# Computing the first eight channels' factors ahead of the rest, the low-rank product behind the first impulse response, and ten repeated transposes ahead of the convolution

## The chip, the cores and the metric

One core of one Trainium2 chip runs the whole program. The metric is the device time of one execution in microseconds (us); lower is better. PE is the matrix engine TensorE, DVE is VectorE, ACT is ScalarE, POOL is GpSimd, SP is SyncE, which here only issues DMAs.

## The reference, cut to what matters

The input `x` has 64 samples, 32 channels and 512 positions, in fp32 (4 MB). Four layers are applied one after another, each added to its input:

```python
# layer 0: a long convolution; its impulse response K comes from complex exponentials
dt = exp(log_dt); A = -exp(log_A_real) + 1j * A_imag; dtA = A * dt[:, None]
Ct = Cc * (exp(dtA) - 1.0) / A
K = 2.0 * einsum('hn,hnl->hl', Ct, exp(dtA[:, :, None] * arange(512))).real     # 32 channels x 512
y = irfft(rfft(x, 1024) * rfft(K, 1024))[..., :512] + x * D[:, None]
x = x + y * (arange(512) < length0[:, None])
# layer 1: masked mean over time, a 5-tap filter over channels, a sigmoid gate
x = x + x * sigmoid(conv5(masked_mean(x, length1)))[:, :, None]
# layer 2: weights rounded to a codebook of 64 codes, plus a low-rank part
delta = lora_B @ lora_A * 0.5
w_eff = codebook_of((weight + delta) / scale) * scale + delta
x = x + x @ w_eff.T
# layer 3: for each sample one of 16 matrices of 32 x 32 that mixes channels
x = x + einsum('bct,bcd->bdt', x, weights[condition])
```

## The kernel before

The instruction streams of the five engines are written out by hand, and each engine runs its own stream strictly in that order. Semaphores are the only link between them. So a step that waits holds up everything written behind it on its engine.

**Parameters and factors.** DVE computes the exponentials and, on 32 partitions, the coefficients, and hands them to PE in three portions (`params` 1, 2 and 3) that PE transposes to one column for each channel. DVE then builds two factors for each of 32 channels: the phases of 16 blocks of 32 positions (`tU`, `fU`, "U") and the phases within a block (`tV`, `fV`, "V"). ACT takes their sines; DVE builds magnitudes by repeated doubling (`magV`, `magU`, from squares that ACT makes) and multiplies all of it. Only this last multiplication is split, by `FACTOR_PARTS = ((0, 8), (8, 32))`; its end is counted in `kfac`.

**Impulse response.** `impulse_response(k)` on PE multiplies the two factors of the channels of `K_PARTS = ((0, 8), (8, 16), (16, 32))`. ACT copies the result out (`kernels_out(k)`) and writes it to a buffer in DRAM, `kpad`. SP reads it back with a step of one element from one partition to the next, so that each partition holds a shifted copy (`hank`, three slots, one pair of channels each), and ACT reverses it into `toep` (the turn of a pair).

**x.** Sixteen groups of `x` (256 KB each) arrive by SP's DMAs. PE transposes each into a bank of `psC` (four banks) and ACT copies it to `xT` (`x_evac(g)`).

**The convolution.** `for i in range(NPAIR)`, 16 pairs of channels: PE multiplies `toep` of the pair with `xT` into one of four `psC` banks, and waits for `conv_used` of the pair four earlier. DVE merges the result into `xT` under a mask (`merge(i)`), ACT makes the rounded part `x_hi` (`upper(i)`) four pairs later, POOL multiplies by the mask of layer 1 (`mtmp`) and DVE sums that (`mean_part`). In front of pairs 11 to 14 PE transposes the effective weights (`weff_transposes`).

**The weights.** The low-rank product: PE transposes `lb`, ACT halves it (`lbT`), PE makes four tiles (`delta(t)`), ACT copies them (`delta_evac(t)`). DVE adds them to `w_in` (`raw`), scales (`normalise`), and finds the codes: for three slots, ACT makes a mask (`beyond(j, t)`, after `below_ready`, two tiles of it in each of pairs 0 to 5) and DVE overlays the code under it (`overlay(j, t)`) on `quant`, which POOL has filled with the lowest code. Then come `weff(t)` and, behind `weff`, POOL's masks of the 16 pairs.

**The rest** (layers 1 to 3 on the merged `xT`) is one dense run of PE after the convolution; the change does not touch it.

SP's queue in its order: small loads, 16 groups of `x`, `w_in` (1 MB), lengths, taps, the zeros of `kpad`, then the reads of `hank` (the first three at once, each later one when the slot has been turned). ACT's queue carries the small parameter loads, `lb`, `la` and the writes of `kpad`. With pair 6 SP waits for `sel_eye` of POOL and writes `wsel` to DRAM; with pair 9 it reads it back in four DMAs.

Of the kernel before, what the change touches and what calls it, by code (L numbers as in the profile page):

```python
# [5 lines left out]
ALU = mybir.AluOpType  # L6
# [19 lines left out]
UPPER_LAG = 4  # L26
MATRICES = 10
# [3 lines left out]
def cond_resid_kernel(nc, x, len_conv, len_gate, codebook, cond, log_dt, C, log_A_real, A_imag, D, conv_w,  # L31
# [16 lines left out]
    with ExitStack() as ctx:  # L48
# [100 lines left out]
        with nc.sbuf_tensor("toep", [P, NSLOT, 2, L], F32) as toep:  # L149
# [24 lines left out]
            "abs_done ab_sq coef_chain pow_chain magV_chain magU_chain first_hank sinV_in sinU_in sin_done kfac kfac_v k_done ksb_ready scale_ready raw_ready "  # L174
            "lbT_done lbT_sb delta_done delta_sb dlt_ready sel_in sel_written sel_loaded "
            "xt_done slot_ready slot_done turned_first turned conv_done conv_used "
            "nrm_sb init codes_ready weff wT_done mt_hi_sb mt_lo_sb masks own_ready len_sb below_ready beyond overlaid slots_sb masked mean_part warm sel_eye shifts_ready g_hi_ready g_lo_ready hi_ready lo_ready ymean gsum_ready gmean_ready taps_ready chan gate_th gated y_hi_sb o_sb_act "
# [47 lines left out]
        def _(sp):  # L225
# [5 lines left out]
            sp.dma_start(w_in[:, :, :], weight.rearrange("(t p) i -> p t i", p=P)).then_inc(S["in_w"], 16)  # L231
# [40 lines left out]
        def _(pool):  # L272
            n = [0]

            def link(ins):
# [22 lines left out]
            pool.wait_ge(S["init"], 1)  # L298
            g.tensor_copy(quant[:, :, :].rearrange("p t (g k) -> p (t g) k", k=P), scodes[:, 0, :].unsqueeze(2).to_broadcast([P, 16, P])
                          ).then_inc(S["init"], 1)  # L300


            pool.wait_ge(in_x[NG - 1], 16)
            pool.wait_ge(S["in_cond"], 16)
            g.indirect_dma_start(wsel[:, :], None, cond_W.rearrange("k c d -> k (c d)"),
                                 bass.IndirectOffsetOnAxis(ap=condi[:, 0:1].bitcast(U32), axis=0)).then_inc(S["sel_in"], 16)


# [6 lines left out]
            last.then_inc(S["masks"], 1)  # L315

# [23 lines left out]
        def _(act):  # L340
# [47 lines left out]
            a.activation(pm[:, 13, :], pm[:, 6, :], ACT.Square).then_inc(S["trig_done"], 1)  # L388
            x_evac(1)
# [8 lines left out]
            act.wait_ge(S["sinU_in"], 1)  # L398
            a.activation(fU[:, 0, :, :], fU[:, 1, :, :], ACT.Abs).then_inc(S["abs_done"], 1)
            square(3)  # L400
            act.wait_ge(S["abs_done"], 1)
            a.activation(sU[:, 0, :, :], fU[:, 0, :, :], ACT.Sin, bias=quarter_rad[:, 0:1], scale=-TWO_PI).then_inc(S["sin_done"], 1)
            square(4)
            a.activation(sU[:, 1, :, :], fU[:, 1, :, :], ACT.Sin, scale=-TWO_PI).then_inc(S["sin_done"], 1)
# [23 lines left out]
            for k in range(len(K_PARTS)):  # L428
                kernels_out(k)
# [705 lines left out]
```

## Time and profile before

| what | value |
|---|---|
| time, median of 3 runs | 149.24 us (147.57 to 150.99) |
| the profiled execution: its time | 147.62 us |
| the profiled execution: its span, first to last instruction | 145.1 us |
| PE busy | 128.1 us, 88% |
| DVE busy | 104.3 us, 72% |
| ACT busy | 70.9 us, 49% |
| POOL busy | 34.1 us, 23% |

The time is the span and some 2.5 us around it. Busy shares are means over stages that differ; the first 39 us, ahead of the convolution, and the 16 pairs are the stages in which the change acts.

### The profile page before, as it was taken

The page shows a single profiled execution, that of the slowest core. Times are in us where ns is not written, and L with a number is a line of the kernel's source. Part 1 is how long each engine was busy: PE and PEld are TensorE (multiplying, and loading weights), DVE is VectorE, ACT ScalarE, POOL GpSimd, SP SyncE. Part 2 cuts the span into 40 slices and gives each one's busy share as a digit, 9 for nine tenths or more (in the row PEclk, how much of TensorE's full clock was granted, in tenths as well). Part 3 has the DMA queues.
Part 4 walks back from the last instruction along what each step waited for, and adds up shares of the span by engine and source line. Part 5 has one row for each costly group of instructions (what it writes and reads, how often), then busy time and mean ns, then how long its engine had stood idle before and what let it go on. Part 6 is the DMA issues. An engine that isn't in the chain of part 4 may idle for free.

```text
span 145.1 us, 2111 instructions
## 1 busy us (share of the span) xinstructions
PE 128.1 (88%) x705; PEld 107.7 (74%) x705; DVE 104.3 (72%) x247; ACT 70.9 (49%) x124; POOL 34.1 (23%) x49
## 2 busy tenths in 40 slices
PE   0369879996299999999999899999999999999991
PEld 0346725485199999999999788888888888888891
DVE  5899993699866888785555899959655555573351
ACT  0467797363499997597896430052211111111131
POOL 7150089200800000999454420000000000000000
PEclk9999995569857999999999999999999999999999
DMA  1899952001998968795400000000121211133313
GB/s 16 263 333 388 388 176 72 0 5 36 294 288 262 298 198 215 237 315 194 151 0 0 2 0 5 0 0 0 57 88 72 77 72 72 72 145 145 145 72 145
DMA packets 14379, 19.22 MB, mean 132 GB/s; under 512 B 5410, under 2 KB 5474, under 8 KB 14370
## 3 DMA queue, kind: packets, MB, share of 16 engines
q1 hardware_dynamic: 12416, 18.49, 37.9%
q10 hardware_dynamic: 1874, 0.35, 1.4%
q0 software_dynamic: 80, 0.26, 0.5%
q8 instruction: 5, 0.08, 0.2%
q14 instruction: 4, 0.03, 0.1%
HBM read 14.56 MB, written 4.54 MB: 132 GB/s over the span
## 4 chain that ended last, share of the span: by engine, by line
PE 80%; DVE 7%; DMA 6%; ACT 3%; issue 1%; SPq 1%
PE psC L1027 28%; PE psC L1039 10%; PE psC L1042 10%; PE psC L1047 10%; PE psC L944 4%; PE psX L937 4%; DMA hank<-kpad 2%; DMA cb<-in_condB_codebook_dram 2%; DVE tp L520 2%; DVE pm L520 2%; PE psX L1063 1%; PE psX L1061 1%; PE psX L1060 1%; DMA kpad<-ksb 1%; DVE ex L520 1%
## 5 line engine op out<-in xcount | busy, mean ns | idle before, releaser
L1027 PE MATMUL psC<-xT,toep 128*128 128x256 f32 (+1 forms) x248 | 41.0, 329 | 3.6 <-ACT toep L472 3.6
L1027 PEld LDWEIGHTS psC<-xT,toep 128*128 128x128 f32 x248 | 38.8, 203 | 5.7 <-issue 3.8
L501 ACT ACTIVATE y_hi<-psC,gate 128x512 fp32r<-128x512 f32 (+1 forms) x16 | 10.3, 662 | 31.8 <-PE psC L1047 12.1
L906 DVE SCALAR_TENSOR_TENSOR y_lo<-psC,gate,y_hi 128x512 fp32r<-128x512 f32 (+1 forms) x16 | 11.5, 716 | 18.2 <-ACT y_hi L501 18.2
L1039 PE MATMUL psC<-mt_hi,x_hi 128*128 128x512 f32 (+1 forms) x64 | 21.8, 382 | 0.7 <-ACT x_hi L441 0.7
L1042 PE MATMUL psC<-mt_lo,x_hi 128*128 128x512 f32 (+1 forms) x64 | 21.9, 381 | 0.0
L944 PE MATMUL psC<-ident,xrows 128*128 128x128 f32 x64 | 15.2, 416 | 7.2 <-DMA xrows<-in_x_dram 7.2
L944 PEld LDWEIGHTS psC<-ident,xrows 128*128 128x128 f32 x64 | 12.3, 218 | 11.0 <-issue 9.1
L778 DVE COPY_PREDICATED xT<-keep,psC 128x512 f32<-128x512 int32 x15 | 10.9, 727 | 9.3 <-PE psC L1027 9.3
L476 ACT COPY toep<-hank 128x1024 f32<-128x1024 f32 x15 | 15.6, 1040 | 3.2 <-PE psC L1027 2.3
L1047 PE MATMUL psC<-mt_hi,x_lo 128*128 128x512 f32 (+1 forms) x64 | 16.1, 378 | 0.0
L1039 PEld LDWEIGHTS psC<-mt_hi,x_hi 128*128 128x128 f32 x64 | 11.9, 188 | 3.3 <-ACT x_hi L441 0.9
L334 POOL TENSOR_TENSOR fU<-xT,mask 128x512 f32<-128x512 f32 x8 | 9.2, 1168 | 21.7 <-DVE quant L834 18.4
L1042 PEld LDWEIGHTS psC<-mt_lo,x_hi 128*128 128x128 f32 x64 | 11.9, 188 | 2.5
L1047 PEld LDWEIGHTS psC<-mt_hi,x_lo 128*128 128x128 f32 x64 | 11.5, 188 | 2.3
L840 DVE TENSOR_TENSOR x_lo<-xT,x_hi 128x512 fp32r<-128x512 f32 x16 | 10.8, 680 | 0.0
L356 ACT COPY xT<-psC 128x512 f32<-128x512 f32 x16 | 9.1, 577 | 3.1 <-PE psC L944 3.0
L334 POOL TENSOR_TENSOR tV<-xT,mask 128x512 f32<-128x512 f32 x8 | 9.2, 1165 | 4.5 <-DVE xT L778 3.5
L434 ACT CAST x_hi<-xT 128x512 fp32r<-128x512 f32 x15 | 9.1, 614 | 1.5 <-DVE xT L778 1.5
L800 DVE COPY_PREDICATED quant<-msk,scodes 128x512 f32<-128x512 int32 x12 | 8.2, 744 | 1.5 <-ACT msk L458 1.5
L458 ACT ACTIVATE msk<-nrm,below 128x512 f32<-128x512 f32 x12 | 8.0, 712 | 0.0
L937 PE MATMUL psX<-la,lbT 64*128 64x512 f32 x8 | 6.5, 900 | 1.6 <-ACT lbT L408 1.6
(218 smaller groups left out, 176.9 us busy)
## 6 DMA issues: line engine op xcount, KB each, us to landing
hank<-kpad SPq DMA_DIRECT2D x15, 512.0 KB, 4.8
xrows<-in_x_dram SPq DMA_DIRECT2D x16, 256.0 KB, 5.9
out_dram<-osb SPq DMA_DIRECT2D x8, 256.0 KB, 2.1
out_dram<-quant SPq DMA_DIRECT2D x8, 256.0 KB, 2.0
w_in<-in_L_cond_weight_dram SPq DMA_DIRECT2D x1, 1024.0 KB, 8.1
hank<-kpad SPq DMA_DIRECT2D x2, 256.0 KB, 3.7
wsel_dram<-wsel SPq DMA_DIRECT2D x1, 256.0 KB, 4.6
wrows<-wsel_dram SPq DMA_DIRECT2D x4, 64.0 KB, 3.6
```

Of the source, the lines that this page charges most:

```text
L334: g.tensor_tensor(mtmp[i % 4].rearrange("p (g h b c) -> p c g h b", h=2, b=GB, c=NC), xT[:, :, :, 2 * i:2 * i + 2, :], mask2[:, :, :].rear ...
L476: a.copy(toep[:, i % NSLOT, :, :], hank[:, i % NSLOT, :, ::-1]).then_inc(S["turned"], 1)
L501: a.activation(y_hi[:, g % 4, part], y_bank(g, step)[:, part], ACT.Copy, scale=gate[:, g:g + 1]).then_inc(S["y_hi_sb"], 1)
L778: v.copy_predicated(dst, kp, psC[i % 4][:, :].rearrange("p (h n b) -> p h n b", h=2, b=GB)).then_inc(S["conv_used"], 1)
L840: v.tensor_tensor(x_lo[:, :, g, :, :].rearrange("p c h b -> p c (h b)"), xT[:, :, g, :, :].rearrange("p c h b -> p c (h b)"), x_hi[:, :, g ...
L906: v.scalar_tensor_tensor(y_lo[:, g % 4, part], y_bank(g, step)[:, part], gate[:, g:g + 1], y_hi[:, g % 4, part].bitcast(F32), ALU.mult, AL ...
L937: m.matmul(psX[1 - t % 2][:, :], lbT[:, t * P:(t + 1) * P], la[:, :], start=True, stop=True).then_inc(S["delta_done"], 1)
L944: last = m.transpose(x_banks[g % 4][:, c * P:(c + 1) * P], xrows[:, g, c * P:(c + 1) * P], ident[:, :])
L1027: last = m.matmul(conv_bank(i, j)[:, o:o + n], toep[:, i % NSLOT, j, d * P:(d + 1) * P], xh[:, 0:n // GB, :], start=(d == 0), stop=(d == N ...
L1039: m.matmul(y_bank(g, step)[:, part], rows(x_hi, g, c), mt_hi[:, c, part], start=(c == 0), stop=False)
L1042: m.matmul(y_bank(g, step)[:, part], rows(x_hi, g, c), mt_lo[:, c, part], start=False, stop=False)
L1047: last = m.matmul(y_bank(g, step)[:, part], rows(x_lo, g, c), mt_hi[:, c, part], start=False, stop=(c == NC - 1))
```

## The change

Everything below is in one edit.

- **DVE.** The phases and magnitudes are computed in two parts, for channels 0 to 7 and then for 8 to 31, and the factors of the first part are finished before the second part is begun. The lowest code's scale is moved behind the phases of the second part.
- **PE.** The transposes of groups 5 to 10 stand ahead of the third portion of parameters, groups 11 to 15 behind it. Then come the transposes of `lb`, `impulse_response(0)`, the four `delta(t)`, and ten transposes of the identity into `psX[1]` that nothing reads. `impulse_response(1)` and `(2)` move behind pair 0, the small product for the slots behind pair 1.
- **ACT.** The sines are split in two parts too; `kernels_out(0)` moves ahead of all `delta_evac`, `kernels_out(1)` and `(2)` behind the turns of pairs 1 and 2. ACT, not POOL, fills `quant` with the lowest code, in two copies behind the turns of pairs 0 and 2. `beyond` moves from pairs 0 to 5 to pairs 3 to 8.
- **POOL.** The masks wait for `kfac` 2, and the indirect DMA of `wsel` comes behind them.
- **DMAs.** `lb` and `la` move from ACT's queue to SP's, behind `x`; `w_in` moves behind the read of `hank` for pair 2; the zeros of `kpad` move to ACT's queue.
- **The overlay** of slot 0 on DVE moves behind `merge(0)`, interleaved with merges like the others.

```diff
@@ SP
             for g in range(NG):
                 sp.dma_start(xrows[:, g, :], x_rows[g]).then_inc(in_x[g], 16)
-            sp.dma_start(w_in[:, :, :], weight.rearrange("(t p) i -> p t i", p=P)).then_inc(S["in_w"], 16)
+            sp.dma_start(lb[:, :, :], lora_B.rearrange("(t p) r -> p t r", p=P)).then_inc(S["in_lb"], 16)
+            sp.dma_start(la[:, :], lora_A).then_inc(S["in_la"], 16)
...
-            sp.wait_ge(S["consts"], 1)
-            sp.dma_start(kpad[:, L:PAD], zpad[:, :]).then_inc(S["pad_written"], 16)
...
+                if i == NSLOT - 1:
+                    sp.dma_start(w_in[:, :, :], weight.rearrange("(t p) i -> p t i", p=P)).then_inc(S["in_w"], 16)
@@ POOL
-            pool.wait_ge(S["init"], 1)
-            g.tensor_copy(quant[:, :, :]..., scodes[:, 0, :]...).then_inc(S["init"], 1)
-            pool.wait_ge(in_x[NG - 1], 16)
-            pool.wait_ge(S["in_cond"], 16)
-            g.indirect_dma_start(wsel[:, :], ...)
+            pool.wait_ge(S["kfac"], 2)
             pool.wait_ge(S["in_len"], 32)
             g.tensor_copy(lenf[:, :, :], leni[:, :, :]).then_inc(S["len_sb"], 1)
...
+            pool.wait_ge(S["in_cond"], 16)
+            g.indirect_dma_start(wsel[:, :], ...)
@@ ACT
+            square(4)
+            x_evac(5)
             square(5)
-            x_evac(5)
+            square(6)
+            sines_of_blocks(0)
+            square(7)
+            x_evac(6)
+            sines_within(0)
+            for g in range(7, NG):
+                x_evac(g)
             act.wait_ge(S["lbT_done"], 1)
             a.mul(lbT[:, :], psX[0][0:R, :], 0.5).then_inc(S["lbT_sb"], 1)
+            kernels_out(0)
             delta_evac(0)
+            sines_of_blocks(1)
             delta_evac(1)
             delta_evac(2)
+            sines_within(1)
             delta_evac(3)
-            for k in range(len(K_PARTS)):
-                kernels_out(k)
...
+                if 1 <= i < len(K_PARTS):
+                    kernels_out(i)
+                if i == 0:
+                    lowest_code(0, 2)
+                if i == 2:
+                    lowest_code(2, 4)
-                if i < 2 * FAST_SLOTS:
-                    beyond(i // 2, 2 * (i % 2))
-                    beyond(i // 2, 2 * (i % 2) + 1)
+                if FIRST_CODES <= i < FIRST_CODES + 2 * FAST_SLOTS:      # FIRST_CODES = 3
+                    j, t = divmod(i - FIRST_CODES, 2)
+                    beyond(j, 2 * t)
+                    beyond(j, 2 * t + 1)
@@ DVE
+            factors(0)
+            block_product(1)
+            within_product(1)
+            block_turns(1)
+            within_turns(1)
+            block_phase(1)
+            within_phase(1)
+            v.tensor_scalar(scodes[:, 0, :], scale, cb[:, 0:1], None, ALU.mult).then_inc(S["scodes_ready"], 1)
+            for k in range(4):
+                double(magV_step, magV, k, k, 1)
+                double(magU_step, magU, k, 5 + k, 1)
+            double(magV_step, magV, 4, 4, 1)
+            factors(1)
...
-            dve.wait_ge(S["init"], 2)
-            for t in range(4):
-                overlay(0, t)
             merge(0)
-            for j in range(1, FAST_SLOTS):
+            dve.wait_ge(S["init"], 2)
+            for j in range(FAST_SLOTS):
                 overlay(j, 0)
                 overlay(j, 1)
-                merge(2 * j - 1)
+                merge(2 * j + 1)
                 overlay(j, 2)
                 overlay(j, 3)
-                merge(2 * j)
+                merge(2 * j + 2)
@@ PE
+            for g in range(5, 11):
+                x_transposes(g)
+            pe.wait_ge(S["params"], 3)
+            pe.wait_ge(S["pow_chain"], 1)
+            param_transpose(0, psB[:, 0:H])
+            param_transpose(1, psB[:, H:2 * H]).then_inc(S["params_T"], 1)
+            for g in range(11, NG):
+                x_transposes(g)
             pe.wait_ge(S["in_lb"], 16)
             ...                                            # four transposes of lb
             impulse_response(0)
+            for t in range(4):
+                delta(t)
+            pe.wait_ge(S["delta_sb"], 3)
+            for _ in range(REPEATS):                       # REPEATS = 10
+                m.transpose(psX[1][:, 0:P], ident[:, :], ident[:, :])
...
+                if i == 0:
+                    pe.wait_ge(S["ksb_ready"], 1)
+                    impulse_response(1)
+                    impulse_response(2)
+                if i == 1:
+                    slot_rows()
```

## Rows read from the trace of the kernel before

**Rows 1.** The chain that ended last, in order of time: start us, us, what.
```profile
29.27 2.74 PE psC L944 x12
...
32.76 0.37 ACT ksb L362
33.15 1.55 DMA kpad<-ksb
34.78 3.57 DMA hank<-kpad
...
39.13 29.78 PE psC L1027 x176
...
69.36 2.35 PE psC L1027 x16
```

**Rows 2.** The timeline of DVE: start us, us, instruction, idle time before it.
```profile
8.26 1.88 DVE L520 TENSOR_TENSOR tp<-tp 128x2 f32<-128x2 f32 x1
...
12.68 0.17 DVE L520 COPY par<-psA 128x32 f32<-128x32 f32 x1
...
16.18 1.21 DVE L520 TENSOR_TENSOR tV<-par,ramp 128x1024 f32<-128x1024 f32 x1
...
20.58 0.20 DVE L688 SCALAR_TENSOR_TENSOR pp<-pm 32x64 f32<-32x64 f32 x1
...
26.26 0.22 DVE L520 COPY par<-psB 128x64 f32<-128x64 f32 x1 [3.20 <-PE psB L948]
...
27.76 0.29 DVE L714 TENSOR_TENSOR tU<-fU,magU 128x128 f32<-128x128 f32 x1
```

**Rows 3.** The timeline of POOL, same columns.
```profile
8.24 1.89 POOL L299 COPY quant<-scodes 128x2048 f32<-128x2048 f32 x1 [3.87 <-DVE scodes L592]
...
58.23 2.29 POOL L334 TENSOR_TENSOR fU<-xT,mask 128x512 f32<-128x512 f32 x2 [18.42 <-DVE quant L834]
```

**Rows 4.** The timeline of PE, same columns.
```profile
13.90 3.62 PE L944 MATMUL psC<-ident,xrows 128*128 128x128 f32 x16
19.13 1.09 PE L937 MATMUL psX<-la,lbT 64*128 64x512 f32 x2 [1.61 <-ACT lbT L408]
20.16 0.66 PE L944 MATMUL psC<-ident,xrows 128*128 128x128 f32 x4
...
23.81 2.07 PE L937 MATMUL psX<-la,lbT 64*128 64x512 f32 x2
```

**Rows 5.** Single microseconds: PE, PEld, DVE, ACT, POOL, then PEclk, DMA share, GB/s.
```profile
21.00:22.00 1.00, 1.00 (x3) 0.13 (x3) 1.00 (x5) 1.00 (x3) 0.81 (x3) 0.82 0.02 4
...
31.00:32.00 1.00, 1.00 (x7) 0.68 (x6) 0.97 (x7) 0.59 (x1) 0.00 (x0) 0.56 0.00 0
...
40.00:41.00 1.00, 1.00 (x5) 0.91 (x5) 0.63 (x1) 1.00 (x3) 0.00 (x0) 0.50 1.02 390
...
45.00:46.00 1.00, 1.00 (x8) 1.00 (x7) 1.00 (x2) 1.00 (x2) 0.00 (x0) 0.74 0.91 338
```

**Rows 6.** The timeline of DVE again, the weights' stage.
```profile
33.14 1.22 DVE L735 TENSOR_TENSOR w_in<-w_in,dlt 128x512 f32<-128x512 f32 x2
...
37.43 0.32 DVE L764 TENSOR_SCALAR below<-slots 128x3 f32<-128x3 f32 x1
```

**Rows 7.** The timeline of ACT: the turns of pairs 4, 5 and 10.
```profile
47.34 1.05 ACT L476 COPY toep<-hank 128x1024 f32<-128x1024 f32 x1
48.30 1.33 ACT L458 ACTIVATE msk<-nrm,below 128x512 f32<-128x512 f32 x2
...
50.04 1.04 ACT L476 COPY toep<-hank 128x1024 f32<-128x1024 f32 x1
...
61.84 1.05 ACT L476 COPY toep<-hank 128x1024 f32<-128x1024 f32 x1 [0.89 <-DMA hank<-kpad]
```

**Rows 8.** DMA issues: KB each, median us from issue to landing.
```profile
hank<-kpad SPq DMA_DIRECT2D x15, 512.0 KB, 4.8
...
kpad<-ksb ACTq DMA_DIRECT2D x1, 32.0 KB, 4.9
```

More of the change, by code:

```diff
@@ L26 @@
 UPPER_LAG = 4
+FIRST_CODES = 3
+REPEATS = 10
 MATRICES = 10
@@ L388, in _, with sines_of_blocks, sines_within @@
             a.activation(pm[:, 13, :], pm[:, 6, :], ACT.Square).then_inc(S["trig_done"], 1)
+            def sines_of_blocks(k):
+                h0, h1 = FACTOR_PARTS[k]
+                act.wait_ge(S["sinU_in"], k + 1)
+                a.activation(fU[:, 0, h0:h1, :], fU[:, 1, h0:h1, :], ACT.Abs).then_inc(S["abs_done"], 1)
+                a.activation(sU[:, 1, h0:h1, :], fU[:, 1, h0:h1, :], ACT.Sin, scale=-TWO_PI).then_inc(S["sin_done"], 1)
+                act.wait_ge(S["abs_done"], k + 1)
+                a.activation(sU[:, 0, h0:h1, :], fU[:, 0, h0:h1, :], ACT.Sin, bias=quarter_rad[:, 0:1], scale=-TWO_PI).then_inc(S["sin_done"], 1)
+            def sines_within(k):
+                h0, h1 = FACTOR_PARTS[k]
+                act.wait_ge(S["sinV_in"], k + 1)
+                a.activation(sV[:, h0:h1, :], fV[:, h0:h1, :], ACT.Sin, bias=phase_rad[:, 0:1], scale=-TWO_PI).then_inc(S["sin_done"], 1)
             x_evac(1)
@@ new lines, in block_turns, with block_phase @@
+            def block_turns(k):
+                h0, h1 = FACTOR_PARTS[k]
+                par_step(v.tensor_scalar, fU[:, 1, h0:h1, :], tU[:, h0:h1, :], ROUND, None, ALU.add)
+            def block_phase(k):
+                h0, h1 = FACTOR_PARTS[k]
+                dve.wait_ge(S["par_chain"], n["par_chain"])
+                v.scalar_tensor_tensor(fU[:, 1, h0:h1, :], fU[:, 1, h0:h1, :], ROUND, tU[:, h0:h1, :], ALU.subtract, ALU.subtract
+                                       ).then_inc(S["sinU_in"], 1)
@@ new lines, in within_product, with within_turns, within_phase @@
+            def within_product(k):
+                h0, h1 = FACTOR_PARTS[k]
+                within_step(v.tensor_tensor, tV[:, h0:h1, :], tau[:, h0:h1].unsqueeze(2).to_broadcast([P, h1 - h0, RS]),
+                            ramp[:, 0:RS].unsqueeze(1).to_broadcast([P, h1 - h0, RS]), ALU.mult)
+            def within_turns(k):
+                h0, h1 = FACTOR_PARTS[k]
+                within_step(v.tensor_scalar, fV[:, h0:h1, :], tV[:, h0:h1, :], phase[:, 0:1], ROUND, ALU.add, ALU.add)
+            def within_phase(k):
+                h0, h1 = FACTOR_PARTS[k]
+                dve.wait_ge(S["within_chain"], n["within_chain"])
+                v.scalar_tensor_tensor(fV[:, h0:h1, :], fV[:, h0:h1, :], ROUND, tV[:, h0:h1, :], ALU.subtract, ALU.subtract
+                                       ).then_inc(S["sinV_in"], 1)
@@ new lines, in _, with double, factors @@
+            pows = [par[:, 2, :]] + [sq[:, k, :] for k in range(8)]
+            magV_step, magU_step = chained("magV_chain"), chained("magU_chain")
+            def double(step, mag, k, of, part):
+                w, (h0, h1) = 1 << k, FACTOR_PARTS[part]
+                dve.wait_ge(S["pow_chain"], of + 1)
+                step(v.tensor_tensor, mag[:, h0:h1, w:2 * w], mag[:, h0:h1, 0:w],
+                     pows[of][:, h0:h1].unsqueeze(2).to_broadcast([P, h1 - h0, w]), ALU.mult)
+            def factors(k):
+                h0, h1 = FACTOR_PARTS[k]
+                hs = slice(h0, h1)
+                al = par[:, 0, hs].unsqueeze(2).to_broadcast([P, h1 - h0, AS])
+                be = par[:, 1, hs].unsqueeze(2).to_broadcast([P, h1 - h0, AS])
+                dve.wait_ge(S["par_chain"], n["par_chain"])
+                dve.wait_ge(S["sin_done"], 3 * k + 2)
+                v.tensor_tensor(sU[:, 0, hs, :], sU[:, 0, hs, :], al, ALU.mult)
+                par_step(v.tensor_tensor, sU[:, 1, hs, :], sU[:, 1, hs, :], be, ALU.mult)
+                dve.wait_ge(S["sin_done"], 3 * k + 3)
+                dve.wait_ge(S["magV_chain"], n["magV_chain"])
+                v.tensor_tensor(sV[:, hs, :], sV[:, hs, :], magV[:, hs, :], ALU.mult).then_inc(S["kfac_v"], 1)
+                par_step(v.tensor_tensor, sU[:, 0, hs, :], sU[:, 0, hs, :], sU[:, 1, hs, :], ALU.add)
+                dve.wait_ge(S["magU_chain"], n["magU_chain"])
+                dve.wait_ge(S["par_chain"], n["par_chain"])
+                v.tensor_tensor(tU[:, hs, ::-1], sU[:, 0, hs, :], magU[:, hs, :], ALU.mult).then_inc(S["kfac"], 1)
@@ L671, in _ @@
             coef_step(v.scalar_tensor_tensor, c1G, G, 2.0, two(cin[0:H, :, 1]), ALU.mult, ALU.mult)
[L674 to L683 removed]
+            double(magV_step, magV, 2, 2, 0)
             coefs_so_far()
```

131 lines of the change are left out of this document (36 added, 95 removed).

## The prediction

> **What bounds the kernel now.** I read the chain in order of time first [rows 1]. From 39.13 on it is almost only PE, the pairs and then the dense rest, so up to there the question is why the first pair starts at 39.13. The chain says: groups 13 to 15 of `x` on PE (29.27, 2.74 us), the first impulse response, ACT's copy (32.76), the write of `kpad` (1.55), the read of `hank` (issued 34.78, 3.57), and ACT's turn up to 39.13. From the copy to the first pair this takes 6.4 us, and from the copy to the read's issue 2.0; the change leaves that path alone. What it changes is what stands ahead of the copy. DVE's timeline [rows 2] shows the first eight channels' factors done at 27.76 + 0.29 = 28.05, so PE gets to `impulse_response(0)` 4 us after it could, behind transposes and the low-rank product. And DVE itself waits 3.20 us, to 26.26, for the third portion's transposes, which PE's order keeps behind three `delta`s, although the portion has been ready since 20.58 + 0.20.
>
> **Part 1: DVE up to the factors.** DVE's operation at 8.26 takes 1.88 us where others of its size take under 0.2 [rows 2]; it runs exactly beside POOL's copy into `quant`, 8.24 for 1.89 [rows 3]. I read it as DVE held up by that copy. The copy goes, and the small scale ahead of it: 1.9 us less on DVE. PE's order lets only part of it through, since the first portion is transposed behind groups 0 to 3, and these wait for data. `lb` and `la` no longer run ahead of `x` (256 KB, at the 390 GB/s of [rows 5] 0.7 us). I take `tau` at 11.2 in place of 12.68: 1.5 us.
> From there to the third portion the six large phase operations shrink to a quarter of their elements. The 128x1024 product takes 1.21, a 128x128 one 0.29 [rows 2]. From start to start the six take 4.5 us now and 1.5 in the new size. So the portion is ready at 20.78 - 1.5 - 3.0 = 16.3.
>
> **Part 2: PE.** The third portion's transposes now stand behind group 10. Sixteen transposes take 3.62 at the rate before 17.5, 0.91 a group [rows 4]. Groups 5 to 10 start at about 12.1 and end at 17.6; with the two transposes (0.35) DVE resumes at 17.9 and, by 26.26 to 28.05, is done 1.8 later: 19.7. That is 8.3 earlier, and PE, not DVE, is again later: groups 11 to 15 and `lb` follow. Four transposes at the higher clock take 0.66, of which pitch 0.6 [rows 4]: six such are 3.5, end 21.4; at the lower rate 5.6, end 23.5. The column of the granted clock starts to mean something only late: it shows 1.00 while PE transposes at 0.91 a group, and at 20.16, in the same column, at 0.6. The pace is the better witness: PE was at 1.2 GHz to 17.5 and at 2.4 at 19. It had done nothing but transposes. I take 21.4; the response and its pass take 0.8, so ACT copies at 22.3 (before 32.76), `hank` is issued at 24.4, and the first pair can start at 28.8 in place of 39.13: 10.3 us, or 8.2 at the lower rate.
> `lb` transposes now wait for `lb` behind all of `x`; it lands about a microsecond behind group 15, near 19, ahead of 20.8.
>
> **Part 3: what stands between.** PE: four `delta`s, 1.0 each at 2.4 GHz (19.13, two records, 1.09) or 2.07 at 1.2 (23.81) [rows 4], then ten transposes of 0.15 to 0.23. At the high clock they end at 22.4 + 4.2 + 1.5 = 28.1, within the wait for `hank`: free. At the low one at 22.6 + 8.2 + 2.3 = 33.1: 4 us late. ACT: `lbT`, four copies and the second sines fill 22.4 to 27.7, also within. DVE finishes the second factors near 29.1, needed by PE only behind pair 0, near 31.2. POOL's masks, eight small operations, follow; `merge(0)` comes some 10 us later than that.
>
> **Part 4: the pairs.** A pair takes 2.35 us at 2.4 GHz (69.36) [rows 1]. `impulse_response(1)`, `(2)` and the slots' product add 1.8 to PE between pairs 0 and 2; before they lay in the idle stretch. Now `w_in`. It is queued behind 1.5 MB of `hank`: 2.5 MB at 390 GB/s [rows 5] are 6.4, and the first read's 3.57 less the 0.7 of its own 256 KB are 2.9 until they flow [rows 1]: 24.4 + 9.3 = 33.7. DVE needs it for `raw`; from 33.14 to the end of `below` at 37.75 it took 4.6 [rows 6], so `below_ready` comes at 38.3. ACT, at pair 3, waits for it ahead of the turn of pair 4: 1.33 + 1.05 [rows 7], so pair 4 starts at about 40.7. The other gate of pair 4: `kpad`'s second part is written behind pair 0 (copied near 32.3, 1.6 to 4.9 to landing), and SP reads it only then (4.8) [rows 8], so the turn ends between 39.7 and 43.0; I take 41.6. PE alone would reach pair 4 at 28.8 + 1.8 + 9.4 = 40.0.
> From pair 4 to 8 ACT does a turn, two masks and an `upper` each: 50.04 - 47.34 = 2.70 [rows 7], more than PE's 2.35. Before, only pairs 4 and 5 had all three, and PE, late from its slow start, never waited for it. The turns of pairs 5 to 9 start at 43.3, 46.0, 48.7, 51.4 and 54.1; pair 9 starts at 55.1. Pair 10 waits for its read: SP issues it behind the four DMAs of pair 9, and ACT had to wait for it 0.89 before too [rows 7]. Four issues take 2.7; from SP's wait for the turn of pair 7 (49.7) I get issue 52.7, landing 57.6, turn 58.6. So pair 10 ends at 60.9, in place of 39.13 + 29.78 = 68.91 [rows 1]: 8.0 us.
>
> **Part 5: what is late next.** The overlays end with pair 8's masks, near 55.4, `weff` near 59, in time for pair 11's transposes at 60.9. POOL's sixteen masks begin behind `weff` as before (58.23, two take 2.29) [rows 3]: 59 + 18 = 77, and the convolution ends near 74.5, so POOL, which had slack, nearly sets the sums over `xT`. DVE can end them at 79.6; PE wants them some 7.3 behind the convolution's end, at 81.8. Hidden, with 2 us to spare. The dense rest keeps its length.
>
> **The sum** against the profiled execution: 147.62 - 8.0 = 139.6 at the high clock. With the `delta`s at 1.2 GHz pair 0 starts 4 us later, but ACT's pace of 2.70 hides most of it: I get pair 10 at 61.8, 7.1 saved, 140.5. With the transposes of `x` slow too, 6 saved, 141.6. The shown runs have their median 1.6 above the profiled one; I add a part, 0.3, to the middle case: forecast 140.8. The measurement tells about 2% from no change, 3 us.
>
> **How much the clock matters.** The column fell within 21 to 22, behind a stretch with `lbT`'s wait and `delta`s, rose within 31 to 32, when PE had done three groups of transposes without a break, fell again in PE's idle wait for `hank`, and rose only within 45 to 46, six microseconds into the pairs [rows 5]. The slow part of the pairs, 39.1 to 45.6 at half the pace, cost about 3.3 us of PE. If the repeats keep or restore the clock, that is saved; ACT's pace returns only a part.
>
> **Rivals.**
> 1. The clock is not held: no transpose raises it, `delta`s run at 2.07 and the pairs start at 1.2 GHz. Then PE is at `impulse_response(0)` at 23.5, at the pairs at 35.1 (the ten transposes cost 2.3 and give nothing), and loses 3.3 in them: 35.1 + 25.9 + 3.3 + 2.3 = 66.6, 2.3 saved: 145.3. The pace at 20.16 and the rise in 31 to 32 speak against it, for it that the lower level lasted from 22 to 31 with PE busy. The Trainium skill (TensorE: Matmul & The Clock Gate, Part 4: PE-mode transpose) says that transposes do not count as activity that lifts the clock; by that rule it would be 145.3. This trace speaks against the rule. Chance 0.09.
> 2. The reads starve: the second part of `kpad` lands 4.9 after its issue and `hank` another 5.6 later, or `w_in` 3 us late; pair 4 starts at 44 to 45, and everything behind it is 2.5 to 3.5 later: 142 to 144. Chance 0.17.
> 3. Slower: DVE stands at `w_in` with `merge(0)` and all codes behind it, and PE can do only four pairs without `merge(0)`. Past 34.6 each microsecond of `w_in` is one of the end. From a landing at 42.6 (18 us behind the first read) the gain is gone; at 47.5 the time is 152.5. A 512 KB read lands in 4.8 [rows 8], so this needs twice what I reckon. Chance 0.03.
> 4. It does more than I say: the second part of `kpad` lands in 1.6 and ACT's masks fit PE's pace: pair 10 ends at 58.5, 137.2. Chance 0.09.
> The forecast (139.5 to 141.7) has 0.62.
>
> **How the numbers follow.** Likeliest 140.8. Leaving out rival 3 and the far end of rival 1, the range is 137.3 to 145.3. Faster by over 2% (below 146.3) in the forecast, rivals 2, 4 and most of 1: 0.90. Within 2%: the rest of rival 1 and the near part of rival 3: 0.07. Slower: 0.03.
>
> **What the next profile would show.** The operation at 8.26 at 0.15; the third portion's copy at 17.9; ACT's copy of `ksb` near 22.3; the first pair near 29 (33 if the `delta`s are slow); `w_in` landing near 34 and DVE waiting for it; ACT at pair 3 waiting for `below`; turns 2.70 apart for pairs 4 to 8; pair 10's end near 61, and 76 us from there to the end, as before. I am wrong if PE waits for merges or for `weff` rather than for turns, if POOL ends the masks after 80, or if the column of the clock is at 0.50 for most of 24 to 40.

## Result and the profile after

| what | before | after |
|---|---|---|
| median (lowest to highest) | 149.48 us (147.57 to 150.99) | 141.3 us (139.93 to 142.0) |
| profiled execution: time, span | 147.62, 145.1 us | 141.28, 138.4 us |

The changed kernel takes 0.9482 of the time before, 95% interval 0.9356 to 0.9608: it is faster by 5.2%. The median forecast was 140.8. Run again in another group it took 0.9391 (0.9313 to 0.947) of the kernel before. Some executions of a kernel are a few per cent slower than its others; the medians here are of all executions, the ratios of the faster ones alone.

PE's timeline after (start us, us, instruction, idle time before it) has the two gates of the convolution and its end; the rows answer to those of [rows 1, 4].

```profile
20.11 0.64 PE L1020 MATMUL psA<-fV,tU 128*16 128x32 f32 x16
...
21.50 2.95 PE L1000 MATMUL psX<-la,lbT 64*128 64x512 f32 x6 [0.62 <-ACT lbT L421]
25.17 1.09 PE L1000 MATMUL psX<-la,lbT 64*128 64x512 f32 x2 [0.72 <-ACT dlt L365]
26.20 1.31 PE L1052 MATMUL psX<-ident 128*128 128x128 f32 x10
28.01 2.59 PE L1089 MATMUL psC<-xT,toep 128*128 128x256 f32 x16 [0.50 <-ACT toep L478]
...
41.09 18.45 PE L1089 MATMUL psC<-xT,toep 128*128 128x256 f32 x112 [0.69 <-ACT toep L482]
59.38 0.61 PE L1066 MATMUL psX<-ident,quant 128*128 128x128 f32 x4
...
74.95 5.54 PE L1108 MATMUL psC<-mt_hi,x_hi 128*128 128x512 f32 x16 [1.82 <-ACT x_hi L447]
```

In the kernel before, the dense rest began so:

```profile
83.23 3.99 PE L1039 MATMUL psC<-mt_hi,x_hi 128*128 128x512 f32 x16 [0.72 <-ACT x_hi L441]
```

The first pair starts at 28.01 instead of 39.13, 11.1 us earlier. The last pair ends where the idle time before 74.95 begins, 73.1; before it was 82.5, so 9.4 are left. Another 1.1 goes to the longer idle time, and 1.55 to the product behind it, 5.54 for sixteen matmuls that took 3.99: 11.1 - 1.7 - 1.1 - 1.55 = 6.7, the difference of the spans. The last term is the clock, in single microseconds (PE, PEld, DVE, ACT, POOL, then PEclk, DMA share, GB/s):

```profile
75.00:76.00 1.00, 1.00 (x4) 0.82 (x5) 1.00 (x3) 0.98 (x2) 0.89 (x1) 0.80 0.00 0
...
77.00:78.00 1.00, 1.00 (x4) 0.71 (x4) 1.00 (x3) 0.00 (x0) 0.00 (x0) 0.50 0.00 0
78.00:79.00 1.00, 1.00 (x4) 0.81 (x3) 1.00 (x2) 0.00 (x0) 0.00 (x0) 0.50 0.00 0
79.00:80.00 1.00, 1.00 (x6) 0.83 (x5) 1.00 (x3) 0.00 (x0) 0.00 (x0) 0.99 0.00 0
```

It fell just behind the idle time of 1.82. From 14 to 75 the column was at 1.00 throughout, and from 17 on PE's pace bears it out: twenty transposes in 2.58 us, the first pair in 2.59.

DVE's timeline has the operation that stood beside POOL's copy [rows 2, 3], the third portion, the end of the first factors and the weights' stage [rows 6]:

```profile
8.09 0.14 DVE L533 TENSOR_TENSOR tp<-tp 128x2 f32<-128x2 f32 x1
...
17.18 0.23 DVE L533 COPY par<-psB 128x64 f32<-128x64 f32 x1 [0.19 <-PE psB L1011]
...
18.58 0.29 DVE L723 TENSOR_TENSOR tU<-fU,magU 128x128 f32<-128x128 f32 x1
...
33.37 0.25 DVE L797 RECIPROCAL inv_scale<-ex 128x16 f32<-128x16 f32 x1 [2.66 <-DMA w_in<-in_L_cond_weight_dram]
...
37.83 0.32 DVE L829 TENSOR_SCALAR below<-slots 128x3 f32<-128x3 f32 x1
...
58.69 0.69 DVE L859 TENSOR_REDUCE w_in<-fU 128x128 f32<-128x512 f32 x1 [0.35 <-POOL fU L331]
59.83 0.69 DVE L859 TENSOR_REDUCE w_in<-fU 128x128 f32<-128x512 f32 x1 [0.45 <-POOL fU L331]
...
73.83 0.43 DVE L854 COPY_PREDICATED xT<-keep,psC 128x256 f32<-128x256 int32 x1
```

ACT's timeline has the wait for `below`, the turn of pair 4, those of pairs 5 and 6 [rows 7], and the last rounded part, which waits for DVE's last merge and for which PE waits at 74.95:

```profile
38.19 1.34 ACT L464 ACTIVATE msk<-nrm,below 128x512 f32<-128x512 f32 x2 [2.20 <-DVE below L829]
39.90 1.04 ACT L482 COPY toep<-hank 128x1024 f32<-128x1024 f32 x1 [0.37 <-DMA hank<-kpad]
...
42.59 1.04 ACT L482 COPY toep<-hank 128x1024 f32<-128x1024 f32 x1
...
45.28 1.04 ACT L482 COPY toep<-hank 128x1024 f32<-128x1024 f32 x1
...
74.29 0.80 ACT L447 CAST x_hi<-xT 128x256 fp32r<-128x256 f32 x3 [0.89 <-DVE xT L854]
```

And the chain says in a few pieces what now sets the time: ACT's copies of `x`, the landing of `w_in`, the product of codes, POOL's masks and what waits for them. Before, from 39.13 on, nearly all of it was PE's [rows 1]. Over the whole span PE's share of the chain was 80% and is now 46%.

```profile
16.55 4.37 ACT xT L352 x9
...
25.29 8.06 DMA w_in<-in_L_cond_weight_dram
...
54.90 2.51 DVE quant L897 x4
...
57.49 1.94 POOL fU L331 x2
...
74.95 5.54 PE psC L1108 x16
```

### The profile page after: what moved, and what is told of

It is laid out like the page before. It is cut to its first block, busy times and chain, and to the rows that moved or that the text cites. A ratio compares the mean times of both kernels' runs of the same rounds, so it can differ in the third digit from the quotient of the medians.

```text
span 138.4 us, 2162 instructions
## 1 busy us (share of the span) xinstructions
PE 123.1 (89%) x715; PEld 104.7 (76%) x715; DVE 103.5 (75%) x262; ACT 71.9 (52%) x129; POOL 29.6 (21%) x48
## 4 chain that ended last, share of the span: by engine, by line
PE 46%; DVE 14%; ACT 13%; DMA 11%; POOL 5%; issue 5%; SPq 3%; DVEq 0%; ACTq 0%
PE psC L1108 11%; PE psC L1111 10%; PE psC L1116 10%; DMA w_in<-in_L_cond_weight_dram 6%; ACT xT L352 5%; DMA xrows<-in_x_dram 3%; DVE xT L843 3%; POOL tV L331 3%; ACT msk L464 3%; POOL fU L331 3%; PE psC L1007 2%; DVE w_in L859 2%; DVE quant L865 2%; DVE quant L897 2%; ACT toep L482 2%
## 5 line engine op out<-in xcount | busy, mean ns | idle before, releaser
L1089 PE MATMUL psC<-xT,toep 128*128 128x256 f32 (+1 forms) x248 | 39.4, 314 | 1.7 <-ACT toep L482 0.7
L1089 PEld LDWEIGHTS psC<-xT,toep 128*128 128x128 f32 x248 | 36.7, 191 | 4.3 <-DVE xT L843 1.6
L1108 PE MATMUL psC<-mt_hi,x_hi 128*128 128x512 f32 (+1 forms) x64 | 23.3, 411 | 1.8 <-ACT x_hi L447 1.8
L1007 PE MATMUL psC<-ident,xrows 128*128 128x128 f32 x64 | 11.8, 350 | 7.3 <-DMA xrows<-in_x_dram 6.3
L1108 PEld LDWEIGHTS psC<-mt_hi,x_hi 128*128 128x128 f32 x64 | 13.1, 205 | 4.8 <-ACT x_hi L447 2.0
L1116 PE MATMUL psC<-mt_hi,x_lo 128*128 128x512 f32 (+1 forms) x64 | 16.1, 378 | 0.0
L1007 PEld LDWEIGHTS psC<-ident,xrows 128*128 128x128 f32 x64 | 9.7, 183 | 8.4 <-issue 7.1
L352 ACT COPY xT<-psC 128x512 f32<-128x512 f32 x16 | 8.4, 594 | 1.5 <-PE psC L1007 1.5
```

What stands on the lines that cost most here:

```text
L352: a.copy(dst, x_banks[g % 4][:, :].rearrange("p (c n) -> p c n", c=NC)).then_inc(xt_sb[g % 4], 1)
L1007: last = m.transpose(x_banks[g % 4][:, c * P:(c + 1) * P], xrows[:, g, c * P:(c + 1) * P], ident[:, :])
L1089: last = m.matmul(conv_bank(i, j)[:, o:o + n], toep[:, i % NSLOT, j, d * P:(d + 1) * P], xh[:, 0:n // GB, :], start=(d == 0), stop=(d == N ...
L1108: m.matmul(y_bank(g, step)[:, part], rows(x_hi, g, c), mt_hi[:, c, part], start=(c == 0), stop=False)
L1116: last = m.matmul(y_bank(g, step)[:, part], rows(x_lo, g, c), mt_hi[:, c, part], start=False, stop=(c == NC - 1))
```

## The experiments

Each ran beside the kernel before, whose medians in the three groups were 149.27, 149.12 and 149.13. Ratios are to that kernel.

**The changed kernel again (`c0_changed`).** 

> The changed kernel again, as the yardstick of this group. Every theory expects 141 us give or take 1, a first pair near 28, PE's wait of about 1.8 us for the rounded part at the end of the pairs, and a stretch at the lower granted clock behind it.

Measured: 140.37 us (138.89 to 142.62), 0.9391 (0.9313 to 0.947). In its profiled execution (span 136.8) the clock was at 0.50 from 26 to 29 in spite of the repeats, and the first pair started at 28.50. Behind the same idle time at the end, 1.80, the clock held and the product took 3.99. So the fall at the end does not happen in each execution, while the idle time stands in both profiles.

**No repeats (`a1_no_repeats`, `a11_sums_later_no_repeats`).**

```diff
-REPEATS = 10
+REPEATS = 0
```

> The changed kernel without its ten transposes. Theory: PE is busy enough with the low-rank product and is idle for under 3 us ahead of the first pair, so the granted clock stays at 1.00 or falls only behind the first pairs, and ACT's pace of 2.70 us from pair 4 on hides most of it: 141 to 142 us, within 1 us of the changed kernel. Rival (the repeats are what holds the clock): the clock falls ahead of the first pair, the first pairs run at half the pace as before the change, PE is some 3 us late and 1.5 to 3 of them reach the end: 142.8 to 144.5 us.

> The kernel with the sums one pair later, without the ten transposes. Theory (the repeats shorten the slow stretch ahead of and in the first pairs, but DVE's and ACT's work up to the codes sets the pace there): within 0.7 us of the same kernel with them, 138 to 139.2 us. Rival (with the end of the pairs no longer waiting, what PE loses in the first pairs shows): 140 to 141.5 us.

Measured: 140.53 (139.52 to 141.76), 0.9413 (0.9337 to 0.9488), against 140.37 of the changed kernel. The second, which has the later sums of `a7_sums_later` below too: 138.74 (137.63 to 139.93), 0.9315 (0.9236 to 0.9394), against 138.48 with repeats. Twice a difference below 0.3 us. Each interval reaches some 1.2 us to either side, so the runs do not tell this from none. PE in `a1_no_repeats`, and the clock from 28 to 33:

```profile
27.86 4.39 PE L1089 MATMUL psC<-xT,toep 128*128 128x256 f32 x13 [1.47 <-ACT toep L478]
```

```profile
28.00:33.00 5.00, 5.00 (x22) 4.52 (x23) 2.69 (x11) 2.40 (x3) 4.23 (x9) 0.50 1.04 373
```

Without them the pairs did begin at 1.2 GHz here, as they did before [rows 5], and this profiled execution has pair 10's end 1.3 us later than the changed kernel's (60.9 against 59.5) and a span 1.3 longer (139.7 against 138.4). But the medians don't follow, and the changed kernel's own second profile also had its fall at 26, with the repeats in place; there the slow stretch ended at 29, without repeats at 33. What the repeats are worth here is too little to show within these intervals. That PE's slow first pairs are partly caught up in the waits that ACT's pace gives it anyway is my reading, and these profiles fit it only in part: without repeats PE began pair 2 at 37.73, 2.4 later than the changed kernel's 35.37, and 1.3 of that was left at pair 10.

**The repeats in the kernel before (`b1_repeats`).** Behind the slots' product, in front of the first pair:

```diff
+            for _ in range(24):
+                m.transpose(psX[1][:, 0:P], ident[:, :], ident[:, :])
```

> The kernel before with 24 transposes of the identity behind its last small product, in PE's idle 3.6 us ahead of the first pair. Theory (transposes count as activity and the slow first pairs cost 3.3 us of PE): the granted clock stays at 1.00 ahead of and in the first pairs and 2 to 3.3 us are saved: 146 to 147.5 us. Rival (transposes do not lift or hold the clock, as the Trainium skill has it in TensorE: Matmul & The Clock Gate, Part 4: PE-mode transpose): the clock falls near 38.7 all the same, no gain, 149 to 150 us.

Measured: 147.25 (146.62 to 147.86), 0.9886 (0.9822 to 0.995). PE, and the clock in single microseconds:

```profile
37.84 4.70 PE L1000 MATMUL psX<-ident 128*128 128x128 f32 x24
42.37 17.88 PE L1029 MATMUL psC<-xT,toep 128*128 128x256 f32 x117
```

```profile
40.00:41.00 1.00, 1.00 (x7) 1.00 (x6) 0.43 (x1) 0.95 (x2) 0.00 (x0) 0.50 1.07 412
41.00:42.00 1.00, 1.00 (x8) 1.00 (x7) 0.60 (x1) 1.00 (x3) 0.00 (x0) 0.66 0.94 327
42.00:43.00 1.00, 1.00 (x9) 0.95 (x8) 0.79 (x2) 1.00 (x2) 0.00 (x0) 1.00 0.96 300
```

The clock rose at 41.7 while PE had done nothing but transposes since 37.84, and it stayed up over the first pair. The first eleven pairs took 26.6 us (176 matmuls) in place of 29.78, but began at 42.37 in place of 39.13, since the 24 transposes outlasted the idle time. So in this profiled execution cost and gain cancel: pair 10 ended at 69.0 as before (68.9), and both spans are 145.1. The gain is in the medians and the ratio, 1.1%; it is under the 2% that counts as faster, and the profile does not show where it arises. The Trainium skill (TensorE: Matmul & The Clock Gate, Part 4: PE-mode transpose) says that a transpose does not count as PE being busy for the clock; these rows speak against it. Transposes can lift the clock; in the changed kernel that was worth nothing that could be measured.

**POOL's copy later, in the kernel before (`b2_copy_late`).** The copy into `quant` moved behind POOL's masks of lengths:

```diff
-            pool.wait_ge(S["init"], 1)
-            g.tensor_copy(quant[...], scodes[...]).then_inc(S["init"], 1)
...
             last.then_inc(S["masks"], 1)
+            pool.wait_ge(S["init"], 1)
+            g.tensor_copy(quant[...], scodes[...]).then_inc(S["init"], 1)
```

> The kernel before with only POOL's copy into the code buffer moved, from DVE's first stage to behind POOL's masks. Theory (the copy stops DVE for 1.75 us, but PE's order, not DVE, sets when the factors are used): DVE's operation at 8.26 takes 0.15, everything on DVE is 1.5 us earlier, the operations that the copy stops at its new place (near 26) have 4 us to spare, and the first pair starts at most 0.5 us earlier: 148.5 to 149.5 us. Rival (the 1.75 us are on the path): 147 to 147.7 us.

Measured: 147.49 (144.9 to 148.44); its executions scatter too much for an interval. The first pair started at 38.14, 1.0 earlier than [rows 1]; I had allowed 0.5, and the median lies in the rival's range. So part of what the copy cost DVE was, by this profile, on the path to the first pair. The operation at 8.26 is short now, and the copy meets another one, a product of 128x128 that takes 0.29 in the kernel before. DVE and POOL:

```profile
8.26 0.14 DVE L520 TENSOR_TENSOR tp<-tp 128x2 f32<-128x2 f32 x1
...
25.88 1.94 DVE L707 TENSOR_TENSOR fU<-fU,par 128x128 f32<-128x128 f32 x1
```

```profile
25.79 1.88 POOL L314 COPY quant<-scodes 128x2048 f32<-128x2048 f32 x1
```

Moved, the copy stops what it then meets: DVE stood for the length of POOL's copy in both kernels, each time at an operation with two inputs. The Trainium skill (GPSIMD Engine Reference, 1. Specifications) says that POOL shares its memory interfaces with VectorE and that operations with two inputs there contend; the rows agree, and add how long: the whole of POOL's copy.

**Low-rank product first (`a5_product_first`).** In PE's and ACT's order:

```diff
+            for t in range(4):
+                delta(t)
             impulse_response(0)
-            for t in range(4):
-                delta(t)
```

> The changed kernel with the four products of the low-rank part, and their copies on ACT, ahead of the first impulse response again; all else as changed. Theory (what stands between the last transposes of x and the first response is on the path, since the write, the read and the turn of the response follow it): the four products and their copies are 4.5 us, the copy of the response moves from 21.2 to near 26, the first pair from 28.0 to 32 to 33, and since the 1 MB load is issued behind the third read everything up to the end moves with it: 144 to 146 us. Rival (ACT's pace and the load behind it absorb a late first pair, as they do with a slow clock): 141.5 to 143 us.

Measured: 147.91 (145.47 to 149.0), 0.9838 (0.977 to 0.9905). The ratio makes it 146.7, 0.7 more than I had allowed. From its profile, beside the changed kernel's:

| point | changed | product first | later |
|---|---|---|---|
| `impulse_response(0)` on PE | 20.11 | 26.33 | 6.2 |
| first pair | 28.01 | 33.94 | 5.9 |
| `w_in` there, DVE goes on | 33.37 | 39.98 | 6.6 |
| `below` | 37.83 | 44.87 | 7.0 |
| `weff` | 54.90 | 62.16 | 7.3 |
| POOL's first mask | 57.49 | 64.75 | 7.3 |
| dense rest | 74.95 | 82.20 | 7.25 |

```profile
39.98 0.25 DVE L797 RECIPROCAL inv_scale<-ex 128x16 f32<-128x16 f32 x1 [4.87 <-DMA w_in<-in_L_cond_weight_dram]
...
44.28 0.29 DVE L826 COPY slots<-psA 128x128 f32<-128x128 f32 x1 [0.50 <-PE psA L1058]
```

```profile
33.94 4.93 PE L1089 MATMUL psC<-xT,toep 128*128 128x256 f32 x16 [4.11 <-ACT toep L478]
...
44.17 22.62 PE L1089 MATMUL psC<-xT,toep 128*128 128x256 f32 x144
```

Two paths carry the delay to the end, and nothing absorbs it. One is `w_in`, which is queued behind the reads of `hank`, then the codes, `weff` and POOL's masks. The other is PE itself: the clock was at 0.50 from 24 to 29 and from 34 to 40, so the products took 5.36, pair 0 took 4.93 instead of 2.59, and pair 2 began at 44.17, 8.8 later than the changed kernel's 35.37; at pair 10 it was still 7.25. Which of the two decides, this run does not separate. The clock held at the end here (the product took 4.00, not 5.54), so the spans differ by 7.25 - 1.55 = 5.7, 138.4 and 144.1; against the second profile of the changed kernel (136.8) it is 7.3. The expectation took the four products and their copies as 4.5 us; it left out the lower clock. And with the first pair 5.2 us earlier than before (33.94 against 39.13), this kernel is only 1.0 shorter in span (144.1 and 145.1): POOL's masks, which began at 58.23 [rows 3], begin at 64.75.

**Sixteen channels first (`a6_sixteen`).**

```diff
-FACTOR_PARTS = ((0, 8), (8, 32))
+FACTOR_PARTS = ((0, 16), (16, 32))
```

> The changed kernel with 16 instead of 8 channels in the first part of the factors. Theory (the order on DVE, ACT and PE gives the gain, the size of the first part little): ACT's sines of the first part grow by 0.6 us and DVE's operations by 2 us, of which 1 us is hidden, since PE uses the factors only at 20.1; the first pair starts 0.7 to 1.2 us later and the time is 0.5 to 1.2 us longer than the changed kernel's: 141 to 142 us. Rival (the small first part is what counts): 143 us or more.

Measured: 141.21 (140.46 to 142.82), 0.9495 (0.9392 to 0.9598). DVE had the factors at 21.13 instead of 18.87, PE was at the response at 22.17 instead of 20.11, at the first pair at 29.69, and at the dense rest at 76.31: 1.4 later than the changed kernel's 74.95, 0.8 in the medians against its second run. So of 2.3 us on DVE 1.4 reach the end in the profiles, and in the medians between none and 0.8. The small first part is worth 1.4 us by the profiles; the intervals overlap, so the medians neither show nor exclude that.

**`w_in` ahead of `hank` (`a2_w_early`).**

```diff
             sp.dma_start(la[:, :], lora_A).then_inc(S["in_la"], 16)
+            sp.dma_start(w_in[:, :, :], weight.rearrange(...)).then_inc(S["in_w"], 16)
...
-                if i == NSLOT - 1:
-                    sp.dma_start(w_in[:, :, :], weight.rearrange(...)).then_inc(S["in_w"], 16)
```

> The changed kernel with the load of the 1 MB of weights straight behind the loads of the low-rank factors, no longer behind the third read of the reversed responses. Theory (from pair 4 to the end of the codes everything hangs on that load, which lands at 33.4, 2.7 us after DVE is ready for it): the load lands near 21, DVE begins at 30.7, the masks' thresholds are ready near 35.5, the read for pair 4 is not behind 1 MB either, so PE no longer waits at pair 4 and the codes, the effective weights and POOL's masks come 2 to 2.7 us earlier; POOL and DVE are then on time at the end of the pairs: 137.5 to 139 us. Rival (ACT's pace of 2.70 us and PE's own work for the first four pairs decide, the load only by chance ends at the same time): under 0.7 us, 139.8 to 141 us.

Measured: 141.33 (140.94 to 143.09), 0.9509 (0.9388 to 0.963): nothing gained, as the rival expected. DVE no longer waits for `w_in`, but then for the slots' product, which PE has behind pair 1; pair 4 has no wait, but a later one does, for a read that SP, held at `sel_eye`, issues late. DVE, ACT and PE:

```profile
36.24 0.29 DVE L825 COPY slots<-psA 128x128 f32<-128x128 f32 x1 [1.87 <-PE psA L1057]
```

```profile
48.44 1.04 ACT L481 COPY toep<-hank 128x1024 f32<-128x1024 f32 x1 [1.13 <-DMA hank<-kpad]
```

```profile
49.63 10.38 PE L1088 MATMUL psC<-xT,toep 128*128 128x256 f32 x64 [1.25 <-ACT toep L481]
```

**POOL's masks not behind `weff` (`a3_masks_early`).**

```diff
-            pool.wait_ge(S["weff"], 4)
             pool.wait_ge(S["masks"], 1)
```

> The changed kernel with one wait less: POOL's masks no longer wait for all four effective weight tiles, so POOL can be four pairs ahead (it has four buffers) when DVE begins the sums. Theory (at the end of the pairs DVE is late because its sums stand ahead of its merges and wait for POOL, and this costs PE 1.8 us of waiting and 1.5 us at the lower clock behind it): the wait shrinks to about 0.7 us as in the kernel before, the clock stays up, 138 to 139.5 us. Rival (DVE itself is full there, 5 us of work for two pairs, and POOL's early masks only slow DVE's overlays, as its copy did in the kernel before): no gain or a loss, 141 to 143 us.

Measured: 141.2 (139.05 to 142.26), 0.9388 (0.929 to 0.9485), no gain. The idle time at the end fell from 1.82 to 0.72, so POOL's late masks had caused the difference. The masks now run beside DVE's overlays, and those take 2.33 a pair instead of 1.37, four times over; the mask itself goes from 1.17 to 1.54, and `weff` came at 57.86 instead of 54.90. The pairs ended 2.7 later, but most of that was there before the first mask could matter: in this profiled execution `w_in` was used at 34.96 (33.37 in the changed kernel's), and pair 4 began at 43.30, 2.2 later. From there to the dense rest it took 33.3 us against 33.9. So beside the overlays the masks cost PE at most 0.5, the shorter wait gave back 1.1, and the difference of 0.6 is too small for these intervals; why the ratio shows none of it stays open. DVE, POOL and PE:

```profile
44.94 2.35 DVE L864 COPY_PREDICATED quant<-msk,scodes 128x512 f32<-128x512 int32 x2
...
55.34 1.36 DVE L864 COPY_PREDICATED quant<-msk,scodes 128x512 f32<-128x512 int32 x2
```

```profile
45.14 1.55 POOL L330 TENSOR_TENSOR fU<-xT,mask 128x512 f32<-128x512 f32 x1 [1.31 <-DVE xT L842]
```

```profile
43.30 18.46 PE L1088 MATMUL psC<-xT,toep 128*128 128x256 f32 x112 [1.46 <-ACT toep L481]
...
76.59 4.00 PE L1107 MATMUL psC<-mt_hi,x_hi 128*128 128x512 f32 x16 [0.72 <-ACT x_hi L446]
```

**DVE's sums one pair later (`a7_sums_later`).**

```diff
-                    if parts < i - 2:
+                    if parts < i - 3:
                         mean_part(parts)
```

> The changed kernel with DVE's sums over POOL's products one pair later, so that fewer of them stand ahead of the last merges. Theory (at the end of the pairs DVE is late because its sums wait for POOL ahead of the merges): the last merges come right behind PE, PE's wait at the end of the pairs falls from 1.8 to about 0.7 us, and the granted clock doesn't fall there: 138.5 to 139.5 us. Rival (POOL itself, which began behind the effective weights, sets the end): the sums after the pairs end later by what was moved, no gain, 140 to 141 us.

Measured: 138.48 (137.66 to 138.99), 0.9331 (0.9241 to 0.942). DVE's last merges no longer stand behind sums that wait for POOL: the first of the last pair's starts at 72.42 instead of 73.83. PE's wait is 1.05 shorter and the clock stays at 1.00 to the end:

```profile
73.55 3.99 PE L1108 MATMUL psC<-mt_hi,x_hi 128*128 128x512 f32 x16 [0.77 <-ACT x_hi L447]
```

The shorter wait is clear in the trace. The time is less so: by the ratios this version gains 2.3 us on the changed kernel's first measurement and 0.9 on its second, and its interval overlaps both. Beside the second profile, where the clock held too, the span is 1.2 shorter (135.6 and 136.8).

**Both, and the matrices later (`a8_w_early_sums_later`, `a10_matrices_later`).** The first joins the edits of `a2_w_early` and `a7_sums_later`. The second also moves SP's write of `wsel` two pairs back, and its read with the users (`MATRICES`):

```diff
-                if i == 6:
+                if i == 8:
                     sp.wait_ge(S["sel_eye"], 1)
...
-                if i == 9:
+                if i == 11:
...
-MATRICES = 10
+MATRICES = 12
```

> Both together: the early load of the weights and the sums one pair later. Theory: ACT's pace and PE's work are then all that is left; the gains add up only in part, since both shorten the same wait at the end of the pairs: 137 to 138.5 us. Rival as for each alone: 140 us.

> The kernel with the early load of the weights and the sums one pair later, and in addition SP's write of the mixing matrices, which waits for POOL, moved from behind the read of pair 6 to behind that of pair 8, their read back from pair 9 to pair 11, and ACT's use of them from pairs 10 to 13 to pairs 12 to 15. Theory (with the early load SP stood at that write until POOL's 42.8, so that the read for pair 7 was late and PE waited 1.6 us): the wait at pair 7 goes, ACT's pace of 2.70 is left, 137 to 138.3 us, 1.2 us under the kernel without this. Rival (PE's wait only moves to the next turn, as ACT is the bound): 138.5 to 139.5 us.

Measured: both edits give 139.57 (138.44 to 140.19), 0.9406 (0.931 to 0.9503), above the range that I gave and no better than the later sums alone (138.48); PE waits 1.64 for a turn at 49.72, as in `a2_w_early`. With the matrices later: 137.38 (135.22 to 140.15), 0.9248 (0.9154 to 0.9342); PE runs from pair 2 to the first transposes of weights without a wait, and the span is 133.2:

```profile
34.78 22.13 PE L1088 MATMUL psC<-xT,toep 128*128 128x256 f32 x144
...
71.29 4.00 PE L1107 MATMUL psC<-mt_hi,x_hi 128*128 128x512 f32 x16 [0.78 <-ACT x_hi L446]
```

This version takes 7.5% less than the kernel before. Its interval lies below that of the changed kernel's first measurement (from 0.9356) and overlaps that of the second (from 0.9313) by its edge. Whether it beats `a7_sums_later` too is open: the profiled spans are 133.2 and 135.6, each the shortest of its four, the medians 137.38 and 138.48, and the intervals overlap.

## Why the forecast held, and which steps failed

The forecast of 140.8 stands beside 141.3 and 140.37, but two of its steps missed, in opposite directions, and a third named the wrong engine.

- **Part 1, DVE.** Right. The operation at 8.26 takes 0.14 at 8.09, and `b2_copy_late` shows that POOL's copy had held it up; the third portion is ready at 16.1 (16.3 was written), its copy comes at 17.18 (17.9).
- **Part 2, PE.** The times are right: the response at 20.11 (21.4), ACT's copy at 21.23 (22.3), the first pair at 28.01 (28.8). The working named PE's transposes as what is late; the chain has ACT's copies of `x` there, nine in a row to 20.9. It also took the low-rank product's place for a matter of PE's time. `a5_product_first` shows that the place is worth 5.3 to 6.7 us by the ratios (5.7 to 7.3 by the spans), most of what the whole change gains, because the pairs, `w_in` and POOL's masks all follow it.
- **Part 3, hidden work.** Right: the `delta`s ran at the higher clock (2.95 for six) and the repeats ended at 27.5, before PE had the first turn. In the second profile the clock fell during the last of the `delta`s, and the first pair came 0.5 later.
- **Part 4, the pairs.** Right up to pair 9: `w_in` at 33.37 (33.7), `below` done at 38.15 (38.3), pair 4 at 41.09 (41.6), turns 2.70 apart from 42.59 (43.3). Then a miss: pair 10 was to wait for its read and end at 60.9; it had no wait and ended at 59.5. I had the four DMAs of the matrices go out behind the turn of pair 7. They stand behind the read of pair 9, which waits for the turn of pair 6, done at 46.3; they began at 46.75, and the read of pair 10 went out at 49.48, not 52.7. That term was 1.4 us too large. SP's queue:

```profile
46.75 2.68 SPq L258 DMA_DIRECT2D wrows<-wsel_dram  x4
49.48 12.38 SPq L249 DMA_DIRECT2D hank<-kpad  x6
```

- **Part 5, "Hidden, with 2 us to spare": the step that failed.** POOL's masks ended at 75.9, earlier than the 77 I wrote, and the sum over `xT` was in time. But I asked only whether the sums are in time for who reads them. DVE is strictly in order, and its sums stand ahead of merges; each that waits 0.35 to 0.45 for POOL holds up a merge, hence `x_hi`, hence PE. The same waits were there before, but POOL began its masks only 0.7 earlier now (57.49 and 58.23), while the pairs end 9.4 earlier: DVE used to catch up in time, and now it doesn't. One of the forecast's own signs of being wrong, PE waiting for merges, came true at this one place. The idle time grew by 1.1, and behind it the clock fell, another 1.55. This term, put at nothing, measured 2.65, and 1.1 in the second profile, where the clock held. `a7_sums_later` takes the wait away by moving the sums behind one more merge; `a3_masks_early` takes it away from POOL's side.

Put together, the sum at the high clock was 139.6; less 1.4, plus 2.65, plus 0.4 by which the time around the span was longer (2.9 against 2.5) is 141.25, and 141.28 was measured. The forecast of 140.8 came nearer than 139.6 because it was the middle case, with slow `delta`s that did not occur (0.9), and the added 0.3. So it was near partly by errors that cancel.

The rivals: transposes lift the clock (`b1_repeats`), against the first. The reads didn't starve: a 512 KB read still landed in 4.6 and `w_in` in 8.06. The third, a landing of `w_in` so late that all is lost, needed 42.6 and saw 33.4. The fourth had ACT keep up with PE, and ACT set the turns 2.70 apart; that pair 10 ended at 59.5, between it and the forecast, was the mis-sized read.

What stays open: no run takes back the split of phases and magnitudes as a whole, or the new order of the transposes of `x`, alone. That these bring the factors from 28.05 to 18.87 is read from the traces; that the low-rank product's place matters, and the size of the first part little, is tested.

## What to carry to other kernels

When a stage gets out of the way, ask of every engine that ran with slack not only whether its results are in time, but what stands behind the instruction that waits for them, in the waiting engine's own order; here sums one pair later took 1.05 us of PE's waiting away with one digit changed. Follow a moved step through the DMA queue into the last stage: the low-rank product's place was worth 5.3 us and more, and a transfer queued behind the ones that it delays was as late as the pairs. An edit can do its work, as transposes do for the clock in `b1_repeats`, and still be worth nothing that can be measured where another engine sets the pace.

## What the runs showed of the hardware

- DVE stands for the whole of a POOL copy, 1.88 and 1.94 us for operations of 128x2 and 128x128 that take 0.14 and 0.29 alone. A product of POOL stretches DVE's predicated copies less: a pair from 1.37 to 2.33 us, with POOL's product from 1.17 to 1.54.
- The granted clock rose to its upper level with PE on transposes alone (`b1_repeats`, 41.7). In front of the dense rest PE was idle 1.8 us in six profiles, and the clock fell behind that in three of them (the changed kernel's first, `a1_no_repeats`, `a2_w_early`) and not in three (`c0_changed`, `a5_product_first`, `a6_sixteen`); with 0.7 to 0.8 us idle it fell in none of the other eight profiles.
- Until its first fall the column of the clock is no witness: it shows 1.00 with four transposes in 0.91 us and with four in 0.6 [rows 4].
